# Two graph-attention layers: the first units by row halves, a new order on ScalarE and GpSimd, one block instead of two, and thirty unread products

## The diff under test

The first two units are converted, turned, weighted and summed by halves of the group's rows (`half_turn`, `half_edges`, `half_sums`). The exponentials of the first two quads go to PSUM. ScalarE converts four units ahead instead of six, with the exponentials of quads 2 to 7 behind the conversions of slots 1, 2, 3, 4, 6, 8. GpSimd's roots, divisions and features are put in another order. The constants' chain no longer waits for the bias's load ahead of the layer-0 matrix. The load of the diagonal goes behind load 40. The general path moves into the first block. TensorE gets 8 + 4 + 8 + 10 products of `ident16` by itself that nobody reads. The core of the diff:

```diff
-    CONV_AHEAD = 6
+    CODES_AHEAD = 4
+    EXPS_AT = (1, 2, 3, 4, 6, 8)
+    DIAG_AT = 40
...
+        ps_exp = [bank[4 + i][:, 256:256 + 2 * Q].rearrange("p (k q) -> p k q", k=2) for i in range(2)]
...
                 load(0)
+                load_x(2)
                 load(1)
-                load_x(2)
...
-                sp.dma_start(diag[:, :], diagonal, allow_slow_non_contiguous=True).then_inc(diag_loaded, 16)
                 for m in range(SLOTS, LOADS):
                     load(m)
+                    if m == DIAG_AT:
+                        sp.dma_start(diag[:, :], diagonal, allow_slow_non_contiguous=True).then_inc(diag_loaded, 16)
...
+                biases()
                 root(0)
                 root(1)
-                features(0)
+                features(0, 0)
+                features(0, 1)
                 features(1)
                 for i in (2, 3):
                     root(i)
                     divide(i)
-                for i in range(2, QUADS):
-                    words(i)
-                    features(i)
-                    if i + 2 < QUADS:
-                        root(i + 2)
-                        divide(i + 2)
+                words(2)
+                root(4)
+                divide(4)
+                features(2)
+                words(3)
+                root(5)
+                divide(5)
+                words(4)
+                features(3)
+                for i in (6, 7):
+                    root(i)
+                    divide(i)
+                    words(i - 1)
+                    features(i - 2)
+                words(7)
+                features(6)
+                features(7)
...
                 codes(0)
-                codes(1)
                 exps(0)
-                copy_xt(2)
                 exps(1)
                 rows(0, 0, ps_row)
-                rows(0, 1, ps_row)
+                copy_xt(2)
+                codes(1)
+                rows(0, 1, ps_row2)
                 copy_xt(3)
+                codes(2)
                 keep(2)
-                codes(2)
                 codes(3)
-                for slot in range(-2, S):
-                    i = slot + 5
-                    if 3 <= i < QUADS:
-                        keep(i)
-                    if 4 <= i + 1 < QUADS:
-                        copy_xt(i + 1)
-                    m = slot + CONV_AHEAD
-                    if m < LOADS:
-                        codes(m)
-                    i = slot + 4
-                    if 2 <= i < QUADS:
-                        exps(i)
+                for slot in range(S):
+                    if 4 <= slot + 4 < QUADS:
+                        copy_xt(slot + 4)
+                    if 3 <= slot + 3 < QUADS:
+                        keep(slot + 3)
+                    if slot + CODES_AHEAD < LOADS:
+                        codes(slot + CODES_AHEAD)
+                    if slot in EXPS_AT:
+                        exps(2 + EXPS_AT.index(slot))
...
+                half_edges(0, 0, 0)
+                half_edges(0, 1, 0)
                 divide(1, inner)
-                for slot in range(S):
+                half_edges(1, 0, 0)
+                half_edges(1, 1, 0)
+                for s in range(2):
+                    half_edges(s, 0, 1)
+                    half_edges(s, 1, 1)
+                stats_later(2, 0)
+                stats_later(2, 1)
+                for slot in range(2, S):
...
+                def half_turn(s, h):
+
+                    pe.wait_ge(codes_ready, h + 1)
+                    for r in range(Q * h, Q * (h + 1)):
+                        ins = nc.tensor.transpose(ps_at[s][:, r * P:(r + 1) * P], a16[:, 0, r, 0, :, s], ident16[:, :])
+                    ins.then_inc(at_half if h == 0 else at_ready, 1)
+
+                def half_sums(s, h):
+                    if h == 0:
+                        if s == 0:
+                            pe.wait_ge(xhat_ready, 1)
+                            pe.wait_ge(parts_half, 2)
+                        else:
+                            pe.wait_ge(parts_ready, 2)
+                    for b in range(2):
+                        pe.wait_ge(p_half if h == 0 else p_ready, 2 * s + b + 1)
+                        ins = products(s, b, h)
+                        if h == 1:
+                            ins.then_inc(mm_done, 1)
...
+                def keep_busy(ps, n):
+
+                    for _ in range(n):
+                        nc.tensor.matmul(ps[:, 0:P], ident16[:, :], ident16[:, :], start=True, stop=True)
+
+                pe.wait_ge(vec_const, 1)
+                keep_busy(bank[0], 8)
                 x_turned(0)
-                weights()
+                weights(0)
                 x_turned(1)
+                weights(1)
+                keep_busy(bank[0], 4)
                 layer0(0)
                 layer0(1)
+                half_turn(0, 0)
+                half_turn(1, 0)
                 x_turned(2)
-                turn(0)
-                turn(1)
+                keep_busy(ps_row, 8)
                 spread(0, 0, ps_row)
-                spread(0, 1, ps_row)
+                pe.wait_ge(xhat_ready, 1)
+                keep_busy(bank[1], 10)
+                half_sums(0, 0)
+                spread(0, 1, ps_row2)
                 x_turned(3)
+                half_turn(0, 1)
+                half_sums(1, 0)
+                half_turn(1, 1)
                 layer0(2)
-                for slot in range(S):
+                half_sums(0, 1)
+                layer0(3)
+                x_turned(4)
+                turn(2)
+                half_sums(1, 1)
+                layer0(4)
+                x_turned(5)
+                turn(3)
+                for slot in range(2, S):
```

More of the change, by code:

```diff
@@ L99, in graph_layers @@
         ps_acc = [[bank[0], bank[1]], [bank[2], bank[3]]]
-        ps_y0 = [quad(2), quad(0)] + [quad(2)] * (QUADS - 2)
-        ps_xt = [bank[7], bank[4], bank[6], bank[6]] + [bank[7]] * (QUADS - 4)
+        ps_y0 = [quad(0), quad(2)] + [quad(2)] * (QUADS - 2)
+        ps_xt = [bank[7], bank[4], bank[6]] + [bank[7]] * (QUADS - 3)
         ps_at = [bank[4 + i][:, :].bitcast(F16) for i in range(NA)]
@@ L210, in graph_layers @@
         codes_ready = sem("codes_ready")
+        bias_ready = sem("bias_ready")
+        at_half = sem("at_half")
         at_ready = sem("at_ready")
+        p_half = sem("p_half")
         p_ready = sem("p_ready")
@@ L242, in quad_tiles @@
             return slice(Q * i, Q * (i + 1))
+        QW = Q * P
+        xhat_t = a8[:, :, :, :].rearrange("p k r n -> p (k r n)").bitcast(F32)
+        wq, wk, w_t, q_cur = (x_tr[:, 0, n * P:(n + 1) * P] for n in range(4))
+        u2_rep = x_tr[:, 1, 0:P]
+        s_cur = sb("s_cur", [P, 1])
+        s_col = sb("s_col", [P, T])
+        neg_max = sb("neg_max", [P, 1])
+        row_sum = sb("row_sum", [P, 1])
+        a_row = a_sb[:, 0, :]
+        scores_row = a_sb[:, 1, :].bitcast(F32)
+        k_t = a_sb[:, 2, :].bitcast(F32)
@@ new lines, in graph_layers @@
+        q_t = a_sb[:, 3, :].bitcast(F32)
+        pairs_flat = e_sb[:, :, :].rearrange("p n c -> p (n c)")
+        p_t = pairs_flat[:, 0:N]
+        mask = pairs_flat[:, N:2 * N]
+        values = f_parts[:, :, :, :].rearrange("p a t d -> p (a t d)").bitcast(F32).rearrange("p (t d) -> p t d", d=D)
+        yg, yg2 = y[:, 0, :], y[:, 1, :]
+        g_loaded = sem("g_loaded")
+        g_made = sem("g_made")
+        g_kept = sem("g_kept")
+        g_small = sem("g_small")
+        g_adj = [sem(f"g_adj{n}") for n in range(2)]
@@ new lines, in graph_layers @@
+        g_query = [sem(f"g_query{n}") for n in range(2)]
+        g_prod = [sem(f"g_prod{n}") for n in range(2)]
+        g_vec = [sem(f"g_vec{n}") for n in range(2)]
+        g_exp = [sem(f"g_exp{n}") for n in range(2)]
+        g_pt = [sem(f"g_pt{n}") for n in range(2)]
+        g_pt_kept = [sem(f"g_pt_kept{n}") for n in range(2)]
+        g_sums = [sem(f"g_sums{n}") for n in range(2)]
+        g_rstd = [sem(f"g_rstd{n}") for n in range(2)]
+        g_stored = sem("g_stored")
+        KEPT = [4 * QUADS, 7 * QUADS]
@@ new lines, in graph_layers, with if_general, tensor_general, product @@
+        SCORED = [16, 10]
+        VARIED = [25, 19]
+        ROWS = [26, 20]
+        def if_general(eng):
+            eng.wait_ge(verdict, 14)
+            return eng.If(eng.value_load(flag[0:1, 0:1]) != 0)
+        def tensor_general(pe):
+            made = [0]
+            def product(ins):
+                made[0] += 1
+                ins.then_inc(g_made, 1)
+                pe.wait_ge(g_kept, made[0])
+            def turned(src):
+                for i in range(QUADS):
+                    for q in range(Q):
+                        ins = nc.tensor.transpose(bank[0][:, q * P:(q + 1) * P], src[:, Q * i + q, :],
+                                                  ident[:, :])
+                    product(ins)
+            def by_rows(w):
+                for i in range(QUADS):
```

(179 more changed lines are left out.)

375 lines of the change are left out of this document (120 added, 255 removed).

## What the kernel has to compute

```python
def layer0(X, A, Wq, Wk, Wv):
    Af = A.astype(X.dtype) + jnp.eye(n, dtype=X.dtype)
    S = (X @ Wq) @ (X @ Wk).T
    mask = jnp.nan_to_num(-jnp.inf * (1.0 - Af), nan=0.0)
    return jax.nn.softmax(S + mask, axis=1) @ (X @ Wv)

def layer1(x, adj, W, b_W, a_vec, b_a):
    h = x @ W.T + b_W
    a1, a2 = (a_vec[:D_OUT], a_vec[D_OUT:])
    e = (h @ a1)[:, None] + (h @ a2)[None, :] + b_a[0]
    e = jnp.where(e > 0, e, 0.2 * e)
    scores = jnp.where(adj > 0, e, jnp.float32(NEG_INF))
    return jax.nn.softmax(scores, axis=1) @ h

x = _layernorm(x + layer0(x, adj, Wq, Wk, Wv), axis=-1)
x = _layernorm(x + layer1(x, adj, W, b_W, a_vec, b_a), axis=-1)
```

## The kernel as it stood

| what | value |
|---|---|
| time, median of 3 runs | 261.4 us (261.37 to 261.62) |
| the profiled execution's own time | 262.75 us |
| its span in the profile | 260.9 us |
| TensorE products busy | 236.3 us (91%) |
| VectorE busy | 185.9 us (71%) |
| ScalarE busy | 155.3 us (60%) |
| GpSimd busy | 59.7 us (23%) |
| the products of `sums` (L880), 768 of them | 185.7 us |
| TensorE's granted clock, 16 to 20 us, 20 to 24 us | 0.54, 0.61 of full speed |
| TensorE's granted clock, 52 to 60 us | 0.67 |

### Profiler output for the unedited kernel

The page is one execution under the profiler, slowest core; times in us unless marked ns, Lnnn a source line. Parts: engine busy times, 40 slices in busy tenths (PEclk is TensorE's granted clock), DMA queues, the critical chain, the costliest instruction groups (busy, mean ns, idle before and its releaser), DMA issues.

```text
span 260.9 us, 3954 instructions
## 1 busy us (share of the span) xinstructions
PE 236.3 (91%) x1493; PEld 133.2 (51%) x1493; DVE 185.9 (71%) x284; ACT 155.3 (60%) x182; POOL 59.7 (23%) x96
## 2 busy tenths in 40 slices
PE   3959999089999999999999999999999999999950
PEld 2946667045555555555555555555555555554520
DVE  1469785937876877797778776977787769788150
ACT  2557886549986985573289965641899751010041
POOL 2183699997000000002030000002300000033040
PEclk9977999869999999999999999999999999999995
DMA  7999979999999999999979999996599100011011
GB/s 204 373 391 387 279 215 391 387 387 387 387 387 387 385 387 387 386 387 385 371 230 284 399 394 387 387 387 222 151 265 403 72 0 0 4 40 40 3 40 45
DMA packets 40938, 71.74 MB, mean 275 GB/s; under 512 B 5843, under 2 KB 6100, under 8 KB 40916
## 3 DMA queue, kind: packets, MB, share of 16 engines
q1 hardware_dynamic: 40480, 71.33, 77.1%
q10 hardware_dynamic: 436, 0.13, 0.2%
HBM read 69.36 MB, written 2.10 MB: 274 GB/s over the span
## 4 chain that ended last, share of the span: by engine, by line
issue 43%; PE 33%; POOL 13%; ACT 4%; DMA 2%; DVE 1%; POOLq 1%; ACTq 0%; DVEq 0%
PE banks L880 23%; PE banks L854 4%; ACT a L439 3%; POOL out_sb L372 2%; POOL frstd L365 2%; PE banks L797 2%; POOL rstd L323 2%; POOL xhat_st L328 2%; DMA bcol<-in_L_gnn_b_W_dram 2%; PE banks L810 1%; POOL f_parts L355 1%; POOL feat L348 1%; POOL f_parts L353 1%; PE banks L895 1%; PE banks L785 1%
## 5 line engine op out<-in xcount | busy, mean ns | idle before, releaser
L880 PE MATMUL banks<-e_sb,f_parts 128*128 128x512 f16 x768 | 185.7, 390 | 0.0
L647 DVE SCALAR_TENSOR_TENSOR e_sb<-R,cr_word,banks 128x1024 f32<-128x1024 f32 x128 | 158.8, 1275 | 36.0 <-PE banks L854 30.9
L439 ACT ACTIVATE a<-a_sb,code_bias 128x2048 fp8e4<-128x2048 int32 x64 | 124.9, 1997 | 22.7 <-PE banks L854 22.5
L880 PEld LDWEIGHTS banks<-e_sb,f_parts 128*128 128x128 f16 x768 | 71.8, 97 | 85.5 <-issue 3.0
L365 POOL TENSOR_TENSOR frstd<-frv,minus_half 128x4 f32<-128x4 f32 x8 | 8.1, 1012 | 174.5 <-DVE frv L672 173.2
L854 PE MATMUL banks<-ident,a 128*128 128x128 f16 x512 | 39.1, 220 | 8.3 <-ACT a L439 8.3
L854 PEld LDWEIGHTS banks<-ident,a 128*128 128x128 f16 x512 | 33.6, 98 | 20.1 <-ACT a L439 9.1
L430 ACT COPY R<-banks 128x512 f32<-128x512 f32 x8 | 4.7, 587 | 23.2 <-PE banks L810 23.2
L455 ACT ACTIVATE junk<-y 128x128 f32<-128x128 f32 x28 | 8.3, 296 | 15.8 <-DVE y L663 15.8
L797 PEld LDWEIGHTS banks<-m0c_um,x_tr 128*128 128x128 f32 x64 | 10.6, 244 | 0.9
L797 PE MATMUL banks<-m0c_um,x_tr 128*128 128x130 f32 x64 | 10.9, 330 | 0.0
(11 more groups left out here) (106 smaller groups left out, 91.7 us busy)
## 6 DMA issues: line engine op xcount, KB each, us to landing
a_sb<-in_adj_dram SPq DMA_DIRECT2D x64, 1024.0 KB, 12.3
x_sb<-in_x_dram SPq DMA_DIRECT2D x8, 256.0 KB, 9.6
out_dram<-out_sb SPq DMA_DIRECT2D x8, 256.0 KB, 4.4
w_nat<-in_L_gnn_W_dram ACTq DMA_DIRECT2D x1, 64.0 KB, 3.3
wv<-in_L_gnn_Wv_dram ACTq DMA_DIRECT2D x1, 64.0 KB, 3.2
acol<-in_L_gnn_a_vec_dram SPq DMA_DIRECT2D x1, 1.0 KB, 3.0
bcol<-in_L_gnn_b_W_dram ACTq DMA_DIRECT2D x1, 0.5 KB, 3.9
ba<-in_L_gnn_b_a_dram ACTq DMA_DIRECT2D x1, 0.0 KB
```

Source lines behind the costliest of these rows:

```text
L439: nc.scalar.activation(a8[:, n % 2, Q * h:Q * (h + 1), k * PW:(k + 1) * PW], a_parts[:, m % SLOTS, :, :], ACT.Relu, bias=code_bias[:, :], ...
L647: nc.vector.scalar_tensor_tensor(out=e_sb[:, k % NE, :], in0=R[:, g % 2, :], scalar=cr_word[:, 0, 2 * t + b:2 * t + b + 1], in1=ps_code[s ...
L880: ins = nc.tensor.matmul(ps_acc[g % 2][h][:, :], f[:, j, :], e_half[:, k % NE, cols, part], start=(j == 0 and n == 0), stop=(j == T - 1 an ...
```

## A guess before measuring

TensorE was taken to set the time, busy nearly without a gap from 54 us, so gains lie before that. 4.0 + 1.9 + 0.6 = 6.5 us; 261.4 - 6.5 = 254.9 us, range 251.5 to 258.0 us.

## Timing with the edit

The kernel now needs 2.6% less time.

The changed kernel took 254.44 us (median of 4 runs, 253.91 to 255.0), the kernel before 261.38 us beside it: a ratio of 0.9737 with a 95% interval of 0.9709 to 0.9766. The profiled execution took 255.0 us, with a span of 253.2 us (before: 262.75 and 260.9).

The account below looks back on a forecast made before the run.

Parts of the forecast that it names:

- The stall that stays: TensorE's stall ahead of the turn of unit 8: falls from 7.66 us to about 3.6 us, winning 4.0 us.
- The front by halves: First two units by halves: unit 2 starts near 29.5 us instead of 31.41 us, winning about 1.9 us.
- The end: Kernel's end: one block instead of two saves perhaps 0.6 us, since the stores fly meanwhile.
- The way to the other side: Halved front's gaps keep TensorE's clock low through units 2 to 6: costs some 10 us, about 265 us; slower 0.08.
- The diagonal's load: Load of the diagonal, moved later: should hide behind the buffers; no size given.

## Looking back

### Why the prediction was right in its sum and mis-sized in a term

**The main cause.** The largest part of the gain, about 4 of the 7.7 us by which the profiled executions differ, comes from the new order on ScalarE and GpSimd, which shortens TensorE's stall ahead of the turn of unit 8 from 7.66 us to 3.57 us. Put alone into the kernel before, the two new loops make the same 3.57 us, and bring the first unit behind the slow one (unit 6) to 54.76 us from 58.77 us. With the two old loops put back into the changed kernel, the stall is 9.04 us and unit 6 starts at 57.75 us instead of 53.91 us, with a time of 259.3 us. So the order moves unit 6 by about 4 us with the rest of the change or without it, and the rest moves it by about 1 us, as much as the unread products are worth by themselves (1.1 us). Which of the two engines' orders does it wasn't separated.

**The stall that stays.** The prediction laid out what ScalarE still has to do behind the last layer-0 product: one copy, two conversions and three exponentials, 5.2 us, against TensorE's 1.6 us of own work, and expected a stall of 3.6 us. It measured 3.57 us; TensorE went on 5.0 us after that product. The unit behind the stall was slow again, 4.87 us against 4.16 us before: 0.7 us lost, which the sum had at nothing. This is chance as much as the change: with the same stall that unit took from 3.79 to 5.14 us on TensorE's timeline in seven executions.

**The front by halves.** The prediction expected unit 2 at 29.5 us, 1.9 us sooner, from the halves, and thought of the unread products as harmless. It started at 29.30 us, but for the most part for another reason than the order of work. With the two new loops alone put into the kernel before, TensorE's order of work stayed the same, the clock was at 1.00 in the profiled execution, and unit 2 started at 30.09 us: about 1.3 of the 2.1 us are clock, which in the profile before stood at 0.54 and 0.61 of full speed between 16 and 24 us. With the halves but without the unread products the clock fell in both profiled executions (0.51 and 0.64, then 0.50 and 0.72) and unit 2 started at 31.18 and 31.09 us, only 0.2 to 0.3 us sooner than before the change. So the 1.9 us came near by luck: the halves by themselves didn't bring them. And the unread products aren't filling only: side by side they are worth 1.1 us (254.63 against 255.71 us). The Trainium skill's page "TensorE: Matmul & The Clock Gate", part 1, says that the gate knows two levels, 1.2 and 2.4 GHz, and follows how busy the array has lately been; the trace agrees, with a granted clock of 0.50 and 0.51, the lower of the two, from 16 to 20 us, with gaps of 1.6 to 2.1 us ahead of and in that stretch, when the unread products were left out. The products are no guarantee: in one run that had them all the clock was 0.70 between 16 and 20 us, and unit 2 started at 30.50 us, though its two gaps there (0.73 and 1.07 us) were no longer than those of the changed kernel's profile (1.69 and 1.07 us, at a clock of 1.00). So the length of the gaps alone doesn't tell the clock. Of the lead at unit 2, 0.5 us went at once: ahead of unit 4 TensorE waited 0.48 us for GpSimd's features, which the new order puts behind a division.

**The end.** This term was mis-sized: 0.6 us forecast for one block instead of two, 2.84 us measured from the flag to the end of the span. The prediction had the second block's cost nearly hidden by the last store. What cost the time was TensorE's jump over the code of the general path at the very end, which the prediction didn't have: it took 3.65 us in the kernel before, and SyncE, whose stores were done, stood 3.3 us for TensorE. With two blocks put back into the changed kernel the jump took 3.83 us, the stretch from the flag to the end 6.2 us instead of 3.16 us, and the time was 257.38 us. With one block and only that jump put back to the end, the jump took 3.88 us, the stretch 8.2 us, of which TensorE stood a second time for 3.3 us, and the time was 259.08 us. The change takes the jump (3.48 us there) to 245.7 us, ahead of TensorE's wait for the verdict: VectorE hands over the verdict's sums only at 249.0 us, so all but 0.2 us of it is hidden. The Trainium skill's page "Runtime: NRT & Kernel Launch", section "Instruction fetch mechanics", says that a taken branch to code that isn't yet fetched makes the engine wait for a DMA fetch; the trace agrees: in each of these four executions one packet of 0.02 MB ran on the instruction queue q8 during TensorE's jump.

**The sum.** Forecast: 4.0 + 1.9 + 0.6 = 6.5 us. In the profiled executions: 2.11 us at unit 2, less about 0.6 us up to the turns ahead of the stall, plus 4.09 us at the stall, less 0.70 us in the slow unit behind it, plus 2.84 us at the end, 7.7 us. So the forecast had 2.2 us too little at the end and 1.0 us too much up to unit 6, where two losses of 0.6 and 0.7 us stood at nothing; these cancel only in part. The medians differ by 6.9 us, not 7.7 us: the profiled execution of the kernel before took 262.75 us, 1.4 us over its median, and that of the changed kernel 255.0 us, 0.6 us over its own. That 254.9 us came so near 254.44 us is partly luck.

**The way to the other side** was that the lower clock holds through units 2 to 6 and costs 10 us. It did not: even without the unread products the clock was back at 1.00 from 24 us until the stall, and leaving them out cost 1.1 us.

**The diagonal's load.** TensorE was busy without a gap from 60 to 240 us before and after, so its new place is not shown to cost or bring anything; it wasn't tried by itself. Nor were the exponentials in PSUM and the constants' chain; they lie within the 1 us that the rest of the change brings at unit 6.

### What to carry to other kernels

When a stall ends on an engine that works in program order, list what stands ahead of the awaited instruction in that engine's own stream, and what each piece waits for; a lead won upstream is in good part lost until that list is shorter (2.5 us of lead became 1.0 us). A rarely taken path's code should be jumped over where the engine waits anyhow, not behind its last work. A front with gaps should be judged at the clock that the profile shows for it, and a few unread products can be cheaper than the gaps.

### What the runs showed of the hardware

TensorE's jump over the general path's code took 3.48 to 3.88 us in four executions, each time with one packet of 0.02 MB on the instruction queue q8, against 0.05 to 0.07 us for the other engines' jumps. At the very end of the kernel it cost 2.8 to 3.0 us of span with two blocks, and 5.1 us with one block, where TensorE stood a second time for 3.3 us. The granted clock in the front isn't a function of TensorE's instruction order alone: the same order up to 24 us gave 0.54 and 0.61 in one execution and 1.00 in another, a difference of 1.3 us at unit 2, and the order with the unread products gave 1.00 from 16 to 20 us in four executions and 0.70 in a fifth. Behind the stall of 3.57 us, which was the same to 0.01 us in seven profiled executions of kernels with the new order, the one slow unit took between 3.79 and 5.14 us.
